# Row attention on 32 images: loads and stores in quarters, the shift on VectorE, and a new order of work on all engines

### What does this kernel compute?

```python
def _L0_conv_ref(x, wq, bq, wk, bk, wv, bv):
    q = jnp.einsum('bhwc,cf->bhwf', x, wq) + bq
    k = jnp.einsum('bhwc,cf->bhwf', x, wk) + bk
    v = jnp.einsum('bhwc,cf->bhwf', x, wv) + bv
    attn = jnp.einsum('bhwc,bhvc->bhwv', k, q)
    attn = jax.nn.softmax(attn, axis=-1)
    out = jnp.einsum('bhwv,bhvc->bhwc', attn, v)
    return out * x

def _gn(v, G=32, eps=1e-05):
    B_, H_, W_, C_ = v.shape
    g = v.reshape(B_, H_, W_, G, C_ // G)
    m = jnp.mean(g, axis=(1, 2, 4), keepdims=True)
    s = jnp.var(g, axis=(1, 2, 4), keepdims=True)
    return ((g - m) / jnp.sqrt(s + eps)).reshape(v.shape)

x = x + _L0_conv_ref(_gn(x), wq, bq, wk, bk, wv, bv)
```

### Which lines change?

Every load and store of an image becomes four of 128 KB (two tiles). Four images, not eight, are loaded ahead. In the loop a load piece and a store piece go out together behind each half of X_lo and each half of the sum with x. The shift moves from POOL to VectorE. POOL makes the probabilities before X_lo; ScalarE does both halves of t before the exponential; TensorE does the scores before the first `transpose_back`, and `v_product` before the second; VectorE transposes the probabilities before the row maximum, and centres the scores after the variance. The gate and the sum take half 0 before half 1.

```diff
--- before.py
+++ after.py
@@ -62,6 +62,10 @@
 
 def tiles(h):
     return slice(h * HT, (h + 1) * HT)
+
+
+def quarter(part):
+    return slice(part * TILES // 4, (part + 1) * TILES // 4)
 
 
 
@@ -184,38 +188,41 @@
 
         @block.sync
         def _(sp):
-            def load(n):
-
-                wait_halves(sp, xT_ready, done(n - TK))
-                wait_halves(sp, res_ready, done(n - TK))
-                sp.dma_start(x_tok[:, n % TK], x_v[n]).then_inc(x_loaded[n % TK], 16)
-
-            def store(n):
-                wait_halves(sp, res_ready, done(n))
-                sp.dma_start(out_v[n], res[:, n % RB]).then_inc(stored[n % RB], 16)
-
-            load(0)
+            def load(n, part):
+
+                if n < IMAGES:
+
+                    wait_halves(sp, xT_ready, done(n - TK))
+                    wait_halves(sp, res_ready, done(n - TK))
+                    sp.dma_start(x_tok[:, n % TK, quarter(part)],
+                                 x_v[n][:, quarter(part)]).then_inc(x_loaded[n % TK], 16)
+
+            def store(n, part):
+                if 0 <= n < IMAGES:
+                    sp.wait_ge(res_ready[part // 2], done(n))
+                    sp.dma_start(out_v[n][:, quarter(part)], res[:, n % RB, quarter(part)]).then_inc(stored[n % RB], 16)
+
+            for part in range(4):
+                load(0, part)
 
             sp.wait_ge(w_loaded, 16 * 5)
-            for n in range(1, TK):
-                load(n)
-            load(8)
-            load(9)
-            for i in range(10, 32):
-                load(i)
-                store(i - 10)
-            store(22)
-            store(23)
-            store(24)
-            store(25)
-            store(26)
-            store(27)
-            store(28)
-            store(29)
-            store(30)
-            store(31)
+            for n in range(1, 4):
+                for part in range(4):
+                    load(n, part)
+
+
+            for i in range(IMAGES + 4):
+                for part, semaphore in ((0, Xlo_ready[0]), (1, Xlo_ready[1])):
+                    if i < IMAGES:
+                        sp.wait_ge(semaphore, done(i))
+                    load(i + 4, part)
+                    store(i - 4, part + 2)
+                for part, semaphore in ((2, res_ready[0]), (3, res_ready[1])):
+                    wait(sp, semaphore, min(done(i - 3), IMAGES))
+                    load(i + 4, part)
+                    store(i - 3, part - 2)
             for n in range(RB):
-                sp.wait_ge(stored[n], 16 * len(range(n, IMAGES, RB)))
+                sp.wait_ge(stored[n], 64 * len(range(n, IMAGES, RB)))
 
         @block.gpsimd
         def _(pool):
@@ -240,12 +247,6 @@
                 pool.wait_ge(vareps_done, done(n))
                 nc.gpsimd.tensor_tensor(x_scale[:, col], var_eps[:, col], minus_half[:], ALU.pow).then_inc(rstd_done, 1)
 
-            def shift(n):
-                col = slice(n % XB, n % XB + 1)
-                pool.wait_ge(rstd_done, done(n))
-                nc.gpsimd.tensor_scalar(x_shift[:, col], mean_var[:, n % XB, 0:1], x_scale[:, col], -1.0,
-                                        ALU.mult, ALU.mult).then_inc(shift_done, 1)
-
             def spread_out(n):
                 pool.wait_ge(bn_done, 2 * done(n))
 
@@ -275,51 +276,46 @@
             def add_x(n, h):
                 pool.wait_ge(gated_ready[h], done(n))
 
-                wait(pool, stored[n % RB], n // RB * 16)
+                wait(pool, stored[n % RB], n // RB * 64)
                 nc.gpsimd.tensor_tensor(res[:, n % RB, tiles(h)], gated[:, n % RB, tiles(h)], x_tok[:, n % TK, tiles(h)],
                                         ALU.add).then_inc(res_ready[h], 1)
 
             spread_out(0)
             rstd(0)
-            shift(0)
...
             for i in range(3, 31):
+                probabilities(i - 2)
                 x_low(i, 0)
                 spread_out(i + 1)
                 x_low(i, 1)
-                probabilities(i - 2)
                 rstd(i + 1)
-                shift(i + 1)
+                add_x(i - 3, 0)
                 add_x(i - 3, 1)
-                add_x(i - 3, 0)
...
@@ -382,16 +378,16 @@
             x_high(1, 0)
             x_high(1, 1)
             t_out(1, 0)
+            t_out(1, 1)
             exponent(0)
-            t_out(1, 1)
             for i in range(1, 31):
                 x_out(i + 1)
                 x_high(i + 1, 0)
                 x_high(i + 1, 1)
                 x_back(i - 1, 0)
                 t_out(i + 1, 0)
+                t_out(i + 1, 1)
                 exponent(i)
-                t_out(i + 1, 1)
                 x_back(i - 1, 1)
...
@@ -427,7 +423,7 @@
 
             def transpose_in(n, h):
                 if h == 0:
-                    pe.wait_ge(x_loaded[n % TK], (n // TK + 1) * 16)
+                    pe.wait_ge(x_loaded[n % TK], (n // TK + 1) * 64)
 
                     wait(pe, xT_used, done(n - 1))
                 for j in range(h * HT, (h + 1) * HT):
@@ -556,25 +552,25 @@
                 v_product(i, 1)
                 transpose_in(i + 2, 0)
                 transpose_in(i + 2, 1)
+                scores(i)
                 transpose_back(i - 1, 0)
-                scores(i)
                 t_product(i + 1, 0)
                 statistics(i + 2)
                 t_product(i + 1, 1)
+                v_product(i + 1, 0)
                 transpose_back(i - 1, 1)
-                v_product(i + 1, 0)
                 o_product(i - 1)
             v_product(30, 1)
...
@@ -638,6 +634,12 @@
                 nc.vector.tensor_scalar(var_eps[:, n % XB:n % XB + 1], mean_var[:, n % XB, 1:2], EPS, XS ** -2, ALU.add,
                                         ALU.mult).then_inc(vareps_done, 1)
 
+            def shift(n):
+                col = slice(n % XB, n % XB + 1)
+                dve.wait_ge(rstd_done, done(n))
+                nc.vector.tensor_scalar(x_shift[:, col], mean_var[:, n % XB, 0:1], x_scale[:, col], -1.0,
+                                        ALU.mult, ALU.mult).then_inc(shift_done, 1)
+
             def row_max(n):
                 dve.wait_ge(s_ready, done(n))
                 nc.vector.tensor_reduce(smax[:, n % SB], s_ps.rearrange("p (n v) -> p n v", v=ROW),
@@ -693,55 +695,59 @@
             aggregate(0)
             variance(0)
             prepare()
...
             for i in range(1, 30):
                 moments(i + 2, 0)
                 moments(i + 2, 1)
                 v_out(i, 1)
+                transpose_p(i - 1)
                 row_max(i)
-                centre(i)
                 aggregate(i + 2)
                 variance(i + 2)
-                transpose_p(i - 1)
+                centre(i)
+                shift(i + 2)
+                v_out(i + 1, 0)
                 row_sum(i)
-                v_out(i + 1, 0)
                 inverse(i)
+                gate(i - 1, 0)
                 gate(i - 1, 1)
-                gate(i - 1, 0)
...
```

More of the change, by code:

```diff
@@ L288, in _ @@
             rstd(1)
-            shift(1)
             x_low(1, 0)
@@ L293, in _ @@
             rstd(2)
-            shift(2)
+            probabilities(0)
             x_low(2, 0)
@@ L297, in _ @@
             x_low(2, 1)
-            probabilities(0)
             rstd(3)
-            shift(3)
             for i in range(3, 31):
+                probabilities(i - 2)
                 x_low(i, 0)
@@ L304, in _ @@
                 x_low(i, 1)
-                probabilities(i - 2)
                 rstd(i + 1)
-                shift(i + 1)
+                add_x(i - 3, 0)
                 add_x(i - 3, 1)
-                add_x(i - 3, 0)
+            probabilities(29)
             x_low(31, 0)
             x_low(31, 1)
-            probabilities(29)
+            add_x(28, 0)
             add_x(28, 1)
-            add_x(28, 0)
             probabilities(30)
+            add_x(29, 0)
             add_x(29, 1)
-            add_x(29, 0)
             probabilities(31)
+            add_x(30, 0)
             add_x(30, 1)
-            add_x(30, 0)
+            add_x(31, 0)
             add_x(31, 1)
-            add_x(31, 0)
         @block.scalar
@@ L563, in _ @@
                 t_product(i + 1, 1)
+                v_product(i + 1, 0)
                 transpose_back(i - 1, 1)
-                v_product(i + 1, 0)
                 o_product(i - 1)
             v_product(30, 1)
+            scores(30)
             transpose_back(29, 0)
-            scores(30)
             t_product(31, 0)
             t_product(31, 1)
+            v_product(31, 0)
             transpose_back(29, 1)
-            v_product(31, 0)
             o_product(29)
             v_product(31, 1)
+            scores(31)
             transpose_back(30, 0)
-            scores(31)
             transpose_back(30, 1)
@@ L695, in _ @@
             prepare()
+            shift(0)
             moments(1, 0)
@@ L699, in _ @@
             variance(1)
+            shift(1)
             v_out(0, 0)
@@ L704, in _ @@
             row_max(0)
```

(26 more changed lines are left out.)

### What did one profiled run look like?

One profiled execution on the slowest core, in us unless ns is written; L12 is line 12 of the kernel. 1 busy time (PEld: TensorE's weight loads), 2 busy tenths in 40 slices (PEclk: granted clock), 3 DMA queues, 4 the chain that ended last, 5 costly groups with the idle time before them and its releaser, 6 DMA issues.

```text
span 267.4 us, 13412 instructions
## 1 busy us (share of the span) xinstructions
PE 228.6 (86%) x5655; PEld 176.0 (66%) x5655; DVE 198.8 (74%) x435; ACT 165.3 (62%) x259; POOL 205.1 (77%) x267
## 2 busy tenths in 40 slices
PE   7658999996899897997997897899989979998850
PEld 3446877675676675875875675676757768776630
DVE  2747888885878785886885786787868858888651
ACT  2356777677456676473777574676775737777420
POOL 3345599989578888596799676799897948999953
PEclk9999999999999999797999999999999979999997
DMA  4990002355553545545155554245555566222535
GB/s 118 265 286 1 6 2 83 86 158 159 159 149 98 150 105 156 147 146 165 21 164 151 160 159 130 77 120 161 158 161 159 154 175 189 77 78 63 143 94 157
DMA packets 67338, 34.67 MB, mean 130 GB/s; under 512 B 1232, under 2 KB 67280, under 8 KB 67280
## 3 DMA queue, kind: packets, MB, share of 16 engines
q1 hardware_dynamic: 66560, 33.56, 44.7%
q10 hardware_dynamic: 720, 0.26, 0.4%
HBM read 17.04 MB, written 16.78 MB: 126 GB/s over the span
## 4 chain that ended last, share of the span: by engine, by line
PE 44%; POOL 28%; issue 15%; DVE 8%; DMA 2%; ACT 1%; POOLq 1%; DVEq 0%; ACTq 0%
POOL res L279 12%; POOL X_lo L272 10%; PE banks L517 7%; PE xT_ps L434 7%; PE vr_ps L532 6%; PE banks L486 5%; PE vr_ps L470 3%; PE banks L455 3%; PE vr_ps L471 3%; PE banks L452 3%; PE vr_ps L472 3%; DVE records L628 3%; POOL x_scale L241 2%; PE banks L453 2%; POOL prob L263 2%
## 5 line engine op out<-in xcount | busy, mean ns | idle before, releaser
L279 POOL TENSOR_TENSOR res<-gated,x_tok 128x512 f32<-128x512 f32 x64 | 80.2, 1275 | 2.2 <-DVE gated L684 2.0
L272 POOL TENSOR_TENSOR X_lo<-X,X_hi 128x512 f16<-128x512 f32 x64 | 74.2, 1160 | 8.9 <-ACT X_hi L351 8.8
L360 ACT ACTIVATE t<-banks,h_col,t_scale 128x512 f32<-128x512 f32 x64 | 49.6, 775 | 36.2 <-PE banks L455 36.0
L373 ACT COPY X_tok<-vr_ps 128x512 f32<-128x512 f32 x64 | 37.2, 583 | 47.4 <-PE vr_ps L532 47.4
L684 DVE SCALAR_TENSOR_TENSOR gated<-banks,o_scale,X_tok 128x512 f32<-128x512 f32 x64 | 45.1, 746 | 25.1 <-PE banks L517 25.1
L673 DVE TENSOR_TENSOR V<-vr_ps,bv_scaled 128x512 f32<-128x512 f32 x64 | 43.7, 683 | 11.0 <-PE vr_ps L472 10.9
L517 PE MATMUL banks<-V,probT 32*32 32x128 f32 x2048 | 37.2, 279 | 14.8 <-issue 12.6
L628 DVE BATCH_NORM_STATS2 records<-xT_ps 128x6 f32<-128x512 f32 x64 | 41.5, 687 | 11.1 <-PE xT_ps L434 11.1
L471 PE MATMUL vr_ps<-w_lo,X_hi 128*128 128x128 f16 x256 | 46.5, 220 | 2.9 <-issue 2.9
L472 PE MATMUL vr_ps<-w_hi,X_lo 128*128 128x128 f16 x256 | 46.6, 220 | 2.0 <-issue 2.0
L470 PE MATMUL vr_ps<-w_hi,X_hi 128*128 128x128 f16 x256 | 46.8, 221 | 0.0
(11 more groups left out here) (66 smaller groups left out, 322.3 us busy)
## 6 DMA issues: line engine op xcount, KB each, us to landing
x_tok<-in_x SPq DMA_DIRECT2D x32, 512.0 KB, 4.4
out_x<-res SPq DMA_DIRECT2D x32, 512.0 KB, 5.3
w_in<-in_L_conv_wq ACTq DMA_DIRECT2D x1, 64.0 KB, 2.2
w_in<-in_L_conv_wk ACTq DMA_DIRECT2D x1, 64.0 KB, 3.9
w_in<-in_L_conv_wv ACTq DMA_DIRECT2D x1, 64.0 KB, 3.2
bv_rows<-in_L_conv_bv ACTq DMA_DIRECT2D x1, 64.0 KB, 3.1
b_in<-in_L_conv_bk ACTq DMA_DIRECT2D x1, 0.5 KB, 3.5
```

The costliest lines, as they stand in the source:

```text
L272: nc.gpsimd.tensor_tensor(by_quarter(X_lo[:, n % HB, half(h)]), in_tiles(X[:, n % XB], h), by_quarter(X_hi[:, n % HB, half(h)]), ALU.subtr ...
L279: nc.gpsimd.tensor_tensor(res[:, n % RB, tiles(h)], gated[:, n % RB, tiles(h)], x_tok[:, n % TK, tiles(h)], ALU.add).then_inc(res_ready[h], 1)
L360: nc.scalar.activation(t[:, n % TB, half(h)], t_ps[h], ACT.Identity, bias=h_col[:], scale=t_scale[:]).then_inc(t_ready[h], 1)
```

### What were the times without the change?

| | before |
|---|---|
| device time, median of 3 runs (lowest, highest) | 269.55 us (268.45, 271.94) |
| the profiled execution: its time, its span | 269.11 us, 267.4 us |
| busy, share of the span: PE, PEld | 86%, 66% |
| busy: DVE, ACT, POOL | 74%, 62%, 77% |
| granted TensorE clock over the span | 0.974 |
| data queue, share of 16 DMA engines' span | 44.7% |
| chain that ended last: PE, POOL, issue, DVE | 44%, 28%, 15%, 8% |

### What did the forecast say?

The prediction took TensorE to set the loop's pace whenever it gets its instructions. From 269.6 us it took 14 us for half the disturbance and 1 us for the last store, giving about 254.5 us, range 243 to 266 us.

### Did it help?

Change in run time: -4.6%.

| | before | after |
|---|---|---|
| device time, median (lowest, highest) | 269.67 us (268.45, 271.94) | 258.08 us (254.94, 258.89) |
| ratio after / before | | 0.954, 95% interval 0.944 to 0.964 |
| span of the profiled execution | 267.4 us | 253.1 us |
| busy share: PE, DVE, ACT, POOL | 86%, 74%, 62%, 77% | 90%, 80%, 67%, 78% |
| data queue, share of 16 engines' span | 44.7% | 47.0% |

The change is faster by 4.6%. Executions that take over 1.5% longer than the fastest of their kernel are left out of every ratio, and of the medians that stand with the experiments. TensorE's matmuls are busy for the same time, 228.6 and 227.8 us; what went is its idle time.

A forecast was written before the change was run, and what follows sets the result against it.

The forecast's parts named there:

- The floor of a step, 6.66 us: In the loop, TensorE's unbroken chain of waits in one quiet image: transposes of x start 6.66 us apart, against 7.55 us mean.
- disturbance: In the loop, time above the quiet pace that is not work: 31 x (7.55 - 6.66) = 27.6 us.
- The idle time under issue is late code: In TensorE's chain, 1.83 and 2.54 us with no data or semaphore behind them were read as late instruction code.
- Shorter pieces let the code in sooner: In the loop, loads and stores cut into four were counted to recover half of the 27.6 us, about 14 us.
- The reason given for it: In the loop, pieces spread over four moments of an image should leave a quarter as much data before a code transfer.
- The moved shift gives almost nothing: Taking the shift from POOL was to give almost nothing, as ScalarE waited for it 1.7 us in all.
- The new orders may cost waits of their own: In the loop, possible waits from the engines' new orders, part of why only half the disturbance was counted; no separate size.
- The end is 1 us sooner: At the kernel's end, the last store starts in halves, perhaps 1 us sooner.
- The way to be slower: All 45 code transfers meet load and store pieces: 50 us instead of 27.6, about 292 us; chance 0.07 for over 2% slower.

### Why the prediction came true, and where its sizes were off

The prediction was 254.5 us, in a range of 243 to 266 us; 258.08 us was measured.

The main cause of the gain is the cut of the 512 KB loads and stores into pieces: with the quarters put into the kernel before, and every engine's order as it was, the kernel took 255.47 us against 269.58 us, a ratio of 0.948 (0.941 to 0.956). TensorE's instruction code comes in 45 transfers of 16 KB on a DMA queue of its own; behind whole-image transfers of data it came late, and TensorE stood still for 19.9 us of 267.4 us.

- *The floor of a step, 6.66 us, read from one quiet image.* It held nearly: with almost all loads and stores left out, the old kernel made a step in 6.76 us. Against 7.55 us before, that gives back 24.5 of the 27.6 us in 31 steps that the prediction called disturbance.
- *The idle time under issue is late code.* This was an inference and is now shown. The pauses stand at one place in every 256 instructions, one of them amid 64 matmuls with no wait between, and with the traffic left out they fell from 19.9 to 3.2 us. The prediction read two pieces of the chain of waits so, 1.83 and 2.54 us. The first is such a pause of TensorE; the second is POOL's wait for VectorE's moments (2.57 us in the timeline), behind a pause of TensorE of 1.98 us.
- *Shorter pieces let the code in sooner; half of 27.6 us of disturbance comes back.* The direction held. The size was a guess that came near: the pauses fell from 19.9 to 5.0 us and the 31 steps from 234.2 to 217.1 us, 17.1 us for the 14 us counted. In the profiled execution, 254.94 us, these 3.1 us too much and a start that came 3.7 us later, which the sum lacked, nearly cancel, so that its time lies so near the forecast is luck.
- *The reason given for it, that spreading the pieces puts a quarter as much data in front of a code transfer.* This step failed. With quarters issued in bursts of 1 MB the kernel took 258.35 us, and with halves in bursts 257.93 us, as good as the spread ones. It's the length of the single transfer that counts, not how much is handed out at a time. Nor was it a quarter: between TensorE's entry into a block and the start of the code transfer the data moved a median of 963 records of 512 bytes before and 484 after. What the cut does is to take away the longest delays. With the new orders, 20 of the 45 code transfers started 3 us or more after the entry with whole images, 10 with halves in bursts and 8 with quarters in bursts; the pauses were 24, 10 and 8. The Trainium skill, "DMA: Bandwidth & Descriptors", section "Queues, rings and completion order", says that each DMA engine takes turns between the queues that have work for it, and drains a whole packet of descriptors from one before it switches. That would fit a code transfer that gets in between pieces, if a piece is what the engine drains; no run here shows the turns themselves, and why a second cut adds so little stays open. The size of the 512-byte records can't be the reason, as all 65,536 are the same with whole images and with quarters.
- *The moved shift gives almost nothing.* For the gain this held, but a cost was overlooked. In the kernel after, VectorE makes the shift of image 0 only after it has prepared the weights: its scale was there at 9.96 us, and the shift began at 13.17 us. The quarters add to it: VectorE's first moments began at 6.53 us in place of 5.89 us (6.5 to 7.0 us in all four profiles with quarters, 5.9 to 6.1 us in the three with whole images). Together they made the first normalization start 3.7 us later than before, and that wasn't in the sum. Moving this shift forward brought the start back to 10.5 us but not the time (258.20 us), so it isn't shown to explain the 3.6 us between forecast and median, which stay open.
- *The new orders may cost waits of their own.* They bring nothing that was measured: with whole images they made the kernel slower, 277.74 against 269.58 us, a ratio of 1.030 (1.015 to 1.045), and with quarters the old orders are as good. The orders did shorten a wait off the path: ScalarE waited 5.0 us for the products of t in place of 36.0 us, and 35.7 us with the quarters in the old orders.
- *The end is 1 us sooner, as the last store starts in halves.* It was 0.9 us, but only about 0.3 us of it lies behind the last sum, where the store is (3.4 us in place of 3.7 us).
- *The way to be slower, that every one of the 45 code transfers meets pieces of data and 50 us are lost.* It didn't come: 8 block boundaries had pauses of 0.5 us or more, and the idle time under issue was 5.0 us in all.

### What carries over to other kernels?

When an engine with thousands of unrolled instructions shows idle time under issue, amid instructions that have no wait between them, count its instructions at each pause: here one constant place in every 256 was the mark of late code. Then look at the length of the data transfers; cutting 512 KB loads and stores in two cost a few more issues here and took the kernel with the new orders from 277.74 to 257.93 us, where the reordering alone gained nothing. A step moved to another engine must also be looked up in the prologue, where that engine's order may hold it up although the loop doesn't.

### What did the runs show of the hardware that wasn't expected?

Code fetching isn't free: at a mean use of the DMA engines of under half (44.7%), with whole-image transfers TensorE stood still for 19.9 us of 267.4 us, and for 3.2 us with nearly none. A code transfer itself took 1.0 us (median) in the kernel before and with nearly no traffic; what grew was the time from TensorE's entry into a block of 256 instructions until the transfer began, from a median of 1.15 us with nearly no traffic to 2.63 us. With the new orders the same bytes cost 24.0 us of idle time in transfers of 512 KB and 7.7 us in transfers of 256 KB, so it isn't the amount of data alone. The pauses vary: profiles of the kernel after and of the same with one small step moved in the prologue had 5.0 and 10.2 us of them, and why isn't shown.
